# A four-layer graph network on one core: PSUM banks of the edge passes are dealt out anew

**Trace summary.** How to read it: one execution, slowest core, us unless ns; L and a number is a source line. 1 busy time by engine, 2 the same in 40 slices (tenths; PEclk the granted TensorE clock), 3 DMA queues, 4 the chain that set the end, 5 groups by cost and what they waited for, 6 DMA issues and landing times.

```text
span 4208.9 us, 64016 instructions
## 1 busy us (share of the span) xinstructions
PE 3663.1 (87%) x23472; PEld 2747.4 (65%) x23472; DVE 2306.4 (55%) x6280; ACT 895.2 (21%) x1914; POOL 2403.8 (57%) x2519
## 2 busy tenths in 40 slices
PE   3877888787777888998787999889999899999999
PEld 2554555455544555555455666666666899999999
DVE  3776667776566767667673656555566222233111
ACT  0111111111122323233232334333333000011011
POOL 4677777777577777777776777777777100000000
PEclk9887767777678878778886778787778899999999
DMA  5433333333244444444432333333333577777775
GB/s 152 113 83 76 82 75 84 81 76 85 59 105 116 111 119 116 111 107 128 117 91 71 101 90 91 93 98 83 92 97 95 210 271 265 271 264 272 255 262 208
DMA packets 168064, 555.29 MB, mean 132 GB/s; under 512 B 75356, under 2 KB 80959, under 8 KB 139006
## 3 DMA queue, kind: packets, MB, share of 16 engines
q1 hardware_dynamic: 57620, 335.55, 24.6%
q0 software_dynamic: 80432, 124.45, 14.6%
q10 hardware_dynamic: 29754, 91.93, 5.8%
HBM read 455.05 MB, written 96.37 MB: 131 GB/s over the span
## 4 chain that ended last, share of the span: by engine, by line
PE 42%; POOL 36%; issue 13%; DMA 6%; DVE 1%; ACT 1%; SPq 0%; ACTq 0%; DVEq 0%; POOLq 0%
POOL gath L850 36%; PE banks L1363 21%; PE banks L1133 5%; PE banks L1093 4%; DMA gath<-table,ids 3%; PE banks L1161 2%; PE banks L1291 2%; PE banks L1090 2%; PE banks L1299 2%; PE banks L1107 2%; DMA ea_of<-in_ea_t 1%; DMA window_at<-start_at 1%; PE banks L1149 0%; DMA gath<-in_dst_now 0%; PE banks L1193 0%
## 5 line engine op out<-in xcount | busy, mean ns | idle before, releaser
L850 POOL DMA_INDIRECT gath<-table,ids x2496 | 2393.6, 959 | 872.7 <-issue 745.7
L1363 PE MATMUL banks<-r_parts,adj_in 128*128 128x288 bf16 x7203 | 889.6, 287 | 8.1 <-DMA adj_in<-adjacency 6.8
L1363 PEld LDWEIGHTS banks<-r_parts,adj_in 128*128 128x128 bf16 x7203 | 883.1, 142 | 9.9 <-issue 7.1
L1133 PE MATMUL banks<-back 128*96 128x104 f32 (+11 forms) x6000 | 796.7, 289 | 11.3 <-DVE back L2160 7.9
L1133 PEld LDWEIGHTS banks<-back 128*96 128x96 f32 x6000 | 757.8, 203 | 66.8 <-issue 50.0
L2155 DVE TENSOR_TENSOR_SCAN scan<-keep_of,scan,banks 96x512 f32<-96x512 bf16 x414 | 526.4, 1271 | 480.0 <-PE banks L1093 479.1
L1090 PE MATMUL banks<-ident,gath 128*96 128x128 f32 x1664 | 319.0, 326 | 395.5 <-DMA gath<-table,ids 175.1
L1581 ACT ACTIVATE adj<-banks 128x392 bf16<-128x392 f32 x800 | 395.1, 494 | 930.0 <-PE banks L1161 922.7
L2184 DVE TENSOR_SCALAR hot_key<-iota_key,key_t 128x392 bf16<-128x392 int16 x1600 | 533.5, 333 | 63.9 <-PE banks L1161 57.8
L1093 PE MATMUL banks<-ea_of,w_edge_of 32*96 32x512 f32 x832 | 564.1, 763 | 0.0
L1161 PE MATMUL banks<-hot_key,hot_src 128*128 128x392 bf16 x1600 | 470.7, 381 | 66.2 <-DVE hot_src L2186 51.3
(11 more groups left out here) (166 smaller groups left out, 2074.6 us busy)
## 6 DMA issues: line engine op xcount, KB each, us to landing
adj_in<-adjacency SPq DMA_DIRECT2D x147, 1568.0 KB, 6.6
adjacency<-adj ACTq DMA_DIRECT2D x100, 784.0 KB
gath<-table,ids POOLq DMA_INDIRECT x2496
ea_of<-in_ea_t SPq DMA_DIRECT2D x78, 512.0 KB
keep_of<-keep_max_d SPq DMA_DIRECT2D x52, 768.0 KB, 22.3
key_runs<-key_lines ACTq DMA_DIRECT2D x4, 896.0 KB, 10.1
table<-x_sb SPq DMA_DIRECT2D x10, 240.0 KB, 4.4
back<-in_x_t SPq DMA_DIRECT2D x12, 192.0 KB, 3.0
```

Source lines behind the costliest of these rows:

```text
L850: pool.indirect_dma_start(gath[:, b, t, :], None, tables[p][:, :], bass.IndirectOffsetOnAxis(ap=ids[:, 1, n:n + 1], axis=0),).then_inc(s_g ...
L1133: m = pe.matmul(band_ps[g % 2][:, at:at + n], rows_in[:, q % 2, t * D:(t + 1) * D], hot_dst[:, q % 2, t, first:first + n], start=False, st ...
L1363: m = pe.matmul(sum_ps[:, u, j, :], adj_in[:, a, :, h], r_parts[:, n % 2, h, :, :].rearrange("p k f -> p (k f)"), start=h == 0, stop=h == ...
```

**Starting point.**

| what | value |
|---|---|
| median of 3 runs | 4209.47 us (4194.62 to 4211.78) |
| the profiled execution | 4210.73 us, its span 4208.9 us |
| edge passes begin: 0, 1, 2; dense products begin | about 57, 1126, 2230; 3297 us |
| TensorE matmul busy | 3663.1 us (87%) |
| VectorE busy | 2306.4 us (55%) |
| ScalarE busy | 895.2 us (21%) |
| GpSimd busy, of it the gathers | 2403.8 us (57%), 2393.6 us in 2496 gathers |
| chain that ended last, by engine | PE 42%, POOL 36%, issue 13%, DMA 6% |
| of it the lines | gathers L850 36%, dense products L1363 21%, band sums L1133 5%, edge product L1093 4% |

**Computes.**

```python
# x: 6250 x 96; src, dst: 106250 edges sorted by dst; edge attributes 32 and 17 wide
def egnn(x, W_msg, W_edge, W_root, b):                       # layer 0 calls this twice
    msg = x[src] @ W_msg + edge_attr_32 @ W_edge
    agg = segment_max(msg, dst)                              # empty nodes: 0
    return leaky_relu(agg + x @ W_root + b)
x = layernorm(x + egnn(egnn(x, ...1), ...2))                 # passes 0 and 1 of the kernel
w = relu(edge_attr_17 @ W1.T + b1) @ W2.T + b2               # pass 2
agg = segment_sum(w * x[src], dst)
x = layernorm(x + relu(x @ Ws.T + bs + agg @ Wn.T + bn))
for _ in range(2): h = segment_sum(norm[:, None] * h[src], dst)     # two hops, h starts as x
x = layernorm(x + h)
agg = segment_sum((x * out_deg**-0.5)[src], dst)             # last layer
x = layernorm(x + (agg @ W) * in_deg**-0.5 + bias)
```

**Patch.** Before, the rows turned back (one bank, 0), the node work of a band (bank 1, and 0 for the last band), the adjacency windows (bank 6) and the first-layer product of pass 2 (bank 0) had one bank each. After, rows turned back take banks 0 and 1 in pass 0 and 0 and 7 in pass 1, windows 6 and 1 in pass 1 and 6 and 7 in pass 2, the first-layer product 0 and 1. The node work of a band moves to the bank (2 or 3) in which that band was summed, so the next band but one waits for it. Waits on the copy out of a bank go from the last use to the use before. Bank 7 is no longer free for the number row that the one-hots read, so in passes 1 and 2 each one-hot becomes four instructions that read a bf16 row in SBUF. In pass 0 the histogram products come ahead of the turning back.

```diff
-        back1_ps = banks[:, 0, 0:QT * D]
-        lines_ps = banks[:, 1, 0:2 * P]
+        back_banks = [[banks[:, b, 0:QT * D] for b in pair] for pair in ((0, 1), (0, 7))]
+        lines_ps = banks[:, 3, 0:2 * P]
         band_ps = [banks[0:D, b, :] for b in (2, 3)]
-        rows_ps = {b: banks[:, b, 0:BAND_BLOCKS * D] for b in (0, 1)}
-        columns_ps = {b: banks[0:D, b, :] for b in (0, 1)}
+        rows_ps = [banks[:, b, 0:BAND_BLOCKS * D] for b in (2, 3)]
+        columns_ps = band_ps
-        window_ps = banks[:, 6, 0:KEYS]
+        window_banks = {p: [banks[:, b, 0:KEYS] for b in pair] for p, pair in ((1, (6, 1)), (2, (6, 7)))}
-        hid1_ps = banks[0:D, 0, :]
+        hid_banks = [banks[0:D, b, :] for b in (0, 1)]
...
                 def turn_back(p, q):
-                    if p > 0 or q > 0:
-                        pe.wait_ge(s_evac, base + q)
+                    if p > 0 or q >= 2:
+                        pe.wait_ge(s_evac, base + q - 1)
...
                 def begin_band(p, g):
-                    if p > 0 or g >= 2:
-                        pe.wait_ge(s_band_out, BANDS * p + g - 1)
+                    if g >= 2:
+                        pe.wait_ge((s_y[1], s_copied[2], s_copied[3])[p], g - 1)
+                    elif p > 0:
+                        pe.wait_ge((s_y[1], s_copied[2])[p - 1], BANDS)
+                    elif g == 1:
+                        pe.wait_ge(s_lines, KEY_BLOCKS)
...
                 def count_window(p, i, k, j):
-                    if n > 0:
-                        pe.wait_ge(s_window_out, n)
+                    if n > 1:
+                        pe.wait_ge(s_window_out, n - 1)
...
+                        if p == 0 and LAG <= s < QUARTERS + LAG:
+                            count(s - LAG)
                         if LAG <= s < QUARTERS + LAG:
                             turn_back(p, s - LAG)
                         if LAG < s <= QUARTERS + LAG:
                             select_ends(p, s - LAG - 1)
-                        if p == 0 and LAG <= s < QUARTERS + LAG:
-                            count(s - LAG)
...
                 def hidden(q):
-                    if q >= 1:
-                        pe.wait_ge(s_hid, q)
-                    else:
-                        pe.wait_ge(s_copied[2], BANDS)
-                    pe.matmul(hid1_ps, weights(2), columns, start=True, stop=True).then_inc(s_hid_ps, 1)
+                    if q >= 2:
+                        pe.wait_ge(s_hid, q - 1)
+                    elif q == 1:
+                        pe.wait_ge(s_window_out, WINDOWS * BUILT)
+                    pe.matmul(hid_banks[q % 2], weights(2), columns, start=True, stop=True).then_inc(s_hid_ps, 1)
...
-                def hots_in_span(q, of):
+                def hots_in_span(p, q, of):
+                    if p > 0:
+                        for t in range(QT):
+                            last = ve.tensor_scalar(hot_dst[:, q % 2, t, :], iota_b[:, 0:WIDE], of[:, QT * q + t:QT * q + t + 1],
+                                                    None, ALU.is_equal)
+                        return last
                     return ve.tensor_tensor(hot_dst[:, q % 2, :, :],
                                             of[:, QT * q:QT * (q + 1)].unsqueeze(2).to_broadcast([P, QT, WIDE]),
                                             span_ps[:, 0:WIDE].unsqueeze(1).to_broadcast([P, QT, WIDE]), ALU.is_equal)
```

More of the change, by code:

```diff
@@ L512, in bands_at @@
             return ending(ready) if 0 <= ready < QUARTERS else []
-        def band_bank(g):
-            return 0 if g == BANDS - 1 else 1
         def of_band(table, g):
@@ L1099, in turn_back @@
                     pe.wait_ge(s_scan, base + q + 1)
-                    if p > 0 or q > 0:
-                        pe.wait_ge(s_evac, base + q)
+                    if p > 0 or q >= 2:
+                        pe.wait_ge(s_evac, base + q - 1)
                     if p == 1 and q == 0:
                         pe.wait_ge(s_start, 1)
-                        pe.wait_ge(s_y[1], BANDS)
                     at = Q * (k % 4)
                     for t in range(QT):
-                        m = pe.transpose(back1_ps[:, t * D:(t + 1) * D], scan[0:D, k // 4, at + t * P:at + (t + 1) * P],
+                        m = pe.transpose(back_banks[p][q % 2][:, t * D:(t + 1) * D], scan[0:D, k // 4, at + t * P:at + (t + 1) * P],
                                          ident[0:D, 0:D])
@@ L1157, in count_window @@
                     pe.wait_ge(s_window_hot, n + 1)
-                    if n > 0:
-                        pe.wait_ge(s_window_out, n)
+                    if n > 1:
+                        pe.wait_ge(s_window_out, n - 1)
                     for a in range(KEY_TILES):
-                        m = pe.matmul(window_ps, hot_src[:, 2 * (k % 2) + j, a, :], hot_key[:, 2 * (k % 2) + j, a, :],
+                        m = pe.matmul(window_banks[p][j], hot_src[:, 2 * (k % 2) + j, a, :], hot_key[:, 2 * (k % 2) + j, a, :],
                                       start=a == 0, stop=a == KEY_TILES - 1)
@@ L1192, in band_products @@
                     for t in range(blocks_in(g)):
-                        m = pe.matmul(rows_ps[band_bank(g)][:, t * D:(t + 1) * D], table[0:W[w].shape[0], g % 2, t * P:(t + 1) * P],
+                        m = pe.matmul(rows_ps[g % 2][:, t * D:(t + 1) * D], table[0:W[w].shape[0], g % 2, t * P:(t + 1) * P],
                                       W[w][:, :], start=True, stop=True)
@@ L1197, in first_products @@
                 def first_products(g):
[L1199 to L1202, removed]
-                    else:
-                        pe.wait_ge(s_evac, QUARTERS)
                     pe.wait_ge(s_leaky, g + 1)
@@ L1208, in second_rows @@
                 def second_rows(g):
[L1210 to L1216, removed]
                     pe.wait_ge(s_leaky, BANDS + g + 1)
                     for t in range(blocks_in(g)):
-                        m = pe.transpose(rows_ps[band_bank(g)][:, t * D:(t + 1) * D], node_t[0:D, g % 2, t * P:(t + 1) * P],
+                        m = pe.transpose(rows_ps[g % 2][:, t * D:(t + 1) * D], node_t[0:D, g % 2, t * P:(t + 1) * P],
                                          ident[0:D, 0:D])
@@ L1227, in second_turn @@
                     for t in range(blocks_in(g)):
-                        m = pe.transpose(columns_ps[band_bank(g)][:, t * P:(t + 1) * P], node[:, g % 2, t, :], ident[:, :])
+                        m = pe.transpose(columns_ps[g % 2][:, t * P:(t + 1) * P], node[:, g % 2, t, :], ident[:, :])
                     m.then_inc(s_nturn[2], 1)
@@ L1236, in third_products @@
                 def third_products(g):
-                    if g == 0:
-                        pe.wait_ge(s_copied[2], BANDS)
[L1240 to L1243, removed]
                     pe.wait_ge(s_band_out, 2 * BANDS + g + 1)
@@ L1570, in evacuate @@
                         act.wait_ge(s_sel, QUARTERS * p + q - 1)
-                    act.activation(back_of[:, q % 2, :], back1_ps, ACT.Copy).then_inc(s_evac, 1)
+                    act.activation(back_of[:, q % 2, :], back_banks[p][q % 2], ACT.Copy).then_inc(s_evac, 1)
                 def take_window(p, i, k, j):
@@ L1580, in take_window @@
                     at = WINDOW * ((2 * k + j) % (WINDOWS // 2))
-                    act.activation(adj[:, half, at:at + WINDOW, :].rearrange("p d h -> p (d h)"), window_ps, ACT.Copy)\
+                    act.activation(adj[:, half, at:at + WINDOW, :].rearrange("p d h -> p (d h)"), window_banks[p][j], ACT.Copy)\
                        .then_inc(s_window_out, 1)
@@ L1622, in take_turned @@
                     act.wait_ge(s_nturn[2], g + 1)
-                    act.activation(node_t[0:D, g % 2, 0:n], columns_ps[band_bank(g)][:, 0:n], ACT.Copy).then_inc(s_nt[2], 1)
+                    act.activation(node_t[0:D, g % 2, 0:n], columns_ps[g % 2][:, 0:n], ACT.Copy).then_inc(s_nt[2], 1)
                 def rows_of(g):
-                    return rows_ps[band_bank(g)].rearrange("p (t f) -> p t f", f=D)[:, 0:blocks_in(g), :]
+                    return rows_ps[g % 2].rearrange("p (t f) -> p t f", f=D)[:, 0:blocks_in(g), :]
                 def leave_y(g):
@@ L1711, in hidden_relu @@
                         act.wait_ge(s_w, q - 1)
-                    act.activation(hid[0:D, q % 2, :], hid1_ps, ACT.Relu, bias=W["edge_in_b"][:, 0:1]).then_inc(s_hid, 1)
+                    act.activation(hid[0:D, q % 2, :], hid_banks[q % 2], ACT.Relu, bias=W["edge_in_b"][:, 0:1]).then_inc(s_hid, 1)
                 for q in range(3):
@@ L2167, in hots_of_ends @@
                         ve.wait_ge(s_sel, QUARTERS * p + q - 1)
-                    hots_in_span(q, rel_end).then_inc(s_hot_end, 1)
+                    hots_in_span(p, q, rel_end).then_inc(s_hot_end, 1)
                 def one_hots(q):
@@ L2333, in message @@
                         ve.wait_ge(s_sel, QUARTERS * 2 + q - 1)
-                    hots_in_span(q, flag)
```

(1 more changed line is left out.)

**Estimate beforehand.** GpSimd's gathers were taken to bound the edge passes; 5 us gained by the banks and 5 us lost to the one-hots summed to 0, so 4209 us, no change, with a range of 4178 to 4236 us.

**Outcome.** Run time went up by 1.0%.

| | before | after |
|---|---|---|
| median | 4204.44 us (10 runs) | 4246.1 us (9 runs) |
| lowest to highest | 4194.62 to 4211.78 us | 4240.78 to 4257.91 us |
| ratio, 95% interval | | 1.0104 (1.0091 to 1.0117) |
| span of the profiled execution | 4208.9 us | 4245.8 us |
| gathers, busy | 2393.6 us | 2440.9 us |

What follows compares the result with a forecast made beforehand.

Steps and rivals of the forecast that it cites:

- GpSimd sets the pace of the edge passes: Three edge passes: GpSimd's 2496 gathers, busy 2393.6 us plus 745.7 us between them, take 3139 of about 3240 us.
- the banks give almost nothing: Edge passes: second banks mostly turn saved stalls into waiting for gathers; 5 us gained in pass 0 and at pass ends.
- stretches in which TensorE works without gaps at the lower clock: Pass 0: most of GpSimd's 31.8 us of waits for TensorE fall there, and a bank does not shorten them.
- the price of the one-hots: Passes 1 and 2: four short VectorE instructions in place of one slow the gathers, counted as 5 us lost.
- 12 ns for each short SBUF instruction: Pass 1: gathers 23 ns longer than in pass 0; if eight short VectorE instructions cause it, each costs GpSimd 12 ns.
- The discount for the f32 output: One-hots of passes 1 and 2: the new instructions write f32, so a quarter of 20 us is counted, 5 us.
- the way to the slower side: Four short one-hot instructions slow gathers as the eight do: 20 us more, 4230 us; slower by over 0.5%: chance 0.22.
- one instruction of 556 ns against four of about 255 ns: VectorE's one-hots: one instruction becomes four, less where they overlap; VectorE, busy 272.74 of 400 us in pass 1, has room.

**Why the prediction was wrong.**

**Main cause, shown: the new one-hots lengthen the gathers.** VectorE makes a one-hot, a table of ones and zeros that TensorE multiplies with, by comparing with a row of numbers. The second banks took bank 7 from this row in passes 1 and 2. So the one-hots now read a bf16 row in SBUF, in four instructions in place of one, and that holds up GpSimd's gathers, the indirect DMAs that fetch the source rows and set the pace. The mean gather of pass 1 went from 971 to 1017 ns and that of pass 2 from 961 to 970 ns, 45.9 us over 1664 gathers, for a loss of 41.7 us. With only the one-hots changed and all banks as before the kernel took 4251.1 us against 4204.5; with the number row back in bank 7, one instruction as before, and the rest of the new banks kept, 4202.5 us against 4206.4.

**What in the one-hots does it, shown in part.** With four instructions that read the row in PSUM the kernel took 4224.2 us against 4206.4. So of the 46.6 us that the new one-hots cost alone, about 18 come with four instructions in place of one, and about 29 with the row in SBUF. These 29 lie in pass 1, where the mean gather is 1026 ns with the row in SBUF and 984 ns with it in PSUM; in pass 2 it is 969 and 971 ns. The row in SBUF is also bf16 and that in PSUM f32. No run had an f32 row in SBUF, so that the place and not the type makes the difference is argued, not shown.

**Right: GpSimd sets the pace of the edge passes.** The pauses between gathers stayed (745.7 and 747.0 us), and gathers that are longer by 45.9 us made a kernel longer by 36.9 us in the two profiled executions, the rest being given back in shorter waits.

**Right: the banks give almost nothing.** The prediction counted 5 us, since eight quarters of gathered rows lie between TensorE and GpSimd. The wait of the gathers for TensorE went from 31.8 to 30.3 us, and the change with bank 7 left to the number row, so without the second bank for the rows turned back in pass 1 and for the windows in pass 2, measured 0.999 of the time before (0.998 to 1.000). One reading on the way was wrong: the prediction put most of these waits into stretches in which TensorE works without gaps at the lower clock. The longest of them, 13.5 us up to 94.1 us from the start, fell at a granted clock of 1.00, which is 2.4 GHz, with TensorE busy for 3.3 us of it, after a wait for the edge attributes; only the next two, 5.4 and 5.0 us, fell at 0.50, which is 1.2 GHz. The line of that wait before the change (total us, times, longest):

```profile
PE banks L1090 <- DMA ea_of<-in_ea_t: 79.2, 2, 56.1
```

**The step that failed: the price of the one-hots.** The prediction set 5 us lost by them against the 5 us gained. It took 12 ns for each short SBUF instruction, from the 23 ns by which a gather of pass 1 was longer than one of pass 0. Four more in each of 416 quarters came to 20 us, and of these it counted a quarter, because the new ones write f32. The mechanism had been named, short SBUF instructions that make gathers longer, but the term was mis-sized: 5 us forecast, 45.9 us measured in the gathers, and 46.6 us in the time of the kernel with the one-hots alone. Two things were wrong with it. The discount for the f32 output had no row behind it. And the full price of 20 us, given as the way to the slower side, was too low as well. In fact the four new instructions of a quarter cost 46 ns on each of its four gathers in pass 1, which is 46 ns for each instruction, and 9 ns for each in pass 2. A price per instruction does not carry over.

**What the prediction did not see: where the operands lie.** It weighed one instruction of 556 ns against four of about 255 ns, so number and time. But one instruction that reads the row in SBUF, 561 ns long, cost with the new banks as much as the four (4254.5 us), and four that read it in PSUM, 308 ns each, cost only 18 us. So number and place do not simply add up. The instruction of the kernel before had one of its two tensors in PSUM (`back<-rel_end,banks` in its row); the prediction read that row for its time alone. The Trainium skill, SBUF — State Buffer, Who interferes with whom, says that VectorE and GpSimd share one pair of SBUF ports, and that VectorE contends for it in its two-port modes, which a tensor_scalar can enter, or with two SBUF inputs against a GpSimd instruction that reads SBUF, but not with at most one SBUF input outside those modes. The runs agree for both forms that read the row in SBUF (1026 and 1013 ns a gather in pass 1 against 971); no run shows the mode in which the four ran. By the same rule the four that read PSUM would not contend themselves, and they still cost 18 us. The same section tells of a probe in which a tensor_tensor did not stall a DMA, and infers that this is because it takes only the read side of the pair; here a tensor_tensor with two SBUF inputs did lengthen indirect gathers, and the measurement decides.

**Open.** Why the same four instructions cost 46 ns a gather in pass 1 and 9 ns in pass 2 is not settled. In pass 1 they stand directly before the eight instructions that make the adjacency windows, and of the 70 gathers over 1.3 us 66 lie beside an unbroken run of eight or twelve that begins with them. In pass 2 the runs of twelve have the one-hots at their end, and the 193 gathers beside them took 979 ns on the mean, none over 1.3 us. So the length of the run alone does not set the price; whether the order does is not shown. An instruction put between one-hots and windows in pass 1, itself with two SBUF inputs, changed nothing (4250.0 us), and no separator free of SBUF inputs was tried. Nor is it settled why four one-hots from PSUM still cost 18 us. Narrowing the four to 103 columns changed neither their time (289 ns) nor the kernel's (4247.4 us), and says nothing on the mode in which they run.

**What to carry to other kernels.**

Where GpSimd issues indirect DMAs back to back and sets the pace, look for each VectorE instruction that loses its PSUM operand: it may be no slower itself (here 561 ns against 556) and still lengthen the gathers. Before a PSUM bank is given to a second buffer, ask what the buffer it displaces kept away from SBUF, and compare that with the waits the second buffer removes on the engine that sets the pace (here 1.5 us of 31.8). A price per instruction, read from others of the same kind, need not hold for the new ones: here 12 ns became 46 in one pass and 9 in another.

**What the runs showed of the hardware that was not expected.**

- A tensor_tensor with both inputs in SBUF (561 ns) lengthens the gathers as four tensor_scalar do: 1013 ns in pass 1, against 973 ns where a tensor_tensor of the same shape reads one input from PSUM (557 ns). The input is bf16 in SBUF and f32 in PSUM.
- A held-up gather does not wait a little more each time: pass 1 had 3 gathers over 1.3 us before and 70 after, the longest 1.80 us, while the median gather of the pass stayed at 944 ns.
